# Attention, projection and the feed-forward stage ahead of them in shared blocks, with tile-level waits and a hand-made SBUF layout

## What was changed

Attention and projection become two classes whose engine programs are methods. The first sequence's two run in one block. The second sequence's two are appended to the engine programs of the first sequence's feed-forward block. Every tile stands at an address written by hand, and where two stages share an address the later writer waits for the semaphores of the earlier readers. Semaphores are cleared inside the feed-forward block, by POOL. Some work moves ahead:

- In the first feed-forward block POOL issues the loads of wv and of the first quarter of wq and wk after the cast of slice 26 of 32. SP loads the first four x tiles after slice 24. The layernorm of these four tiles (statistics, power, normalisation) is woven between the last slices.
- The x tiles for the projection are requested at query block 29 of 32, and no longer at the start of a block.
- The projection of a tile waits for the outputs that it reads: the first four tiles need query block 28 only. The last query block's reciprocal and scaling are moved on DVE, behind the statistics of projection tile 0.
- The column tile of the layernorm has four slots where it had two, and the statistics wait for the tile four back.

```diff
--- before.py
+++ after.py
...
-W1G_AT = 221152
+AT = {
+    "xqfm": 0, "ivfm": 32 << 10, "attn": 40 << 10, "wo": 72 << 10, "xn1": 88 << 10,
+    "wst": 120 << 10, "qk": 136 << 10, "vsb": 152 << 10, "pt": 188672, "sq": 196864,
+    "lnst": 198912, "one": 199232, "bnd": 199488, "wr8": 199680, "wf8": 201728, "wsum": 205824,
+    "xb": 88 << 10, "yq": 104 << 10, "xn2": 112 << 10, "qi": 136 << 10, "xqt": 140 << 10,
+    "p4st": 196864, "w1g": 198912,
+    "yi": 40 << 10, "sgb": 44 << 10, "acc": 46 << 10, "atmp": 50 << 10,
+    "m4": 55296, "kc": 55360, "stt": 55424, "mv": 55520, "vk": 55552,
+    "hb": 56 << 10, "hal": 65792, "s0": 66560, "accf": 70656, "fsb": 72 << 10, "x2b": 80 << 10,
+    "gact": 88 << 10, "w2q": 152 << 10, "s2": 188672,
+}
...
+    ctx.base = (nc.sbuf_base + 31) // 32 * 32
+    ctx.ps = [nc.alloc_psum_tensor(n, [128, c], F32) for n, c in (("psa", 1024), ("psb", 1024), ("psc", 2048))]
     _p0(ctx)
-    for s in range(SEQS):
-        if s:
-            _zero_semaphores(ctx)
-        _seq(ctx, s)
+    xqfm = [ctx.place(s, "xqfm", [128, DC * S], BF16) for s in range(SEQS)]
+    ivfm = [ctx.place(s, "ivfm", [128, S], F32) for s in range(SEQS)]
+    attn = [ctx.place(s, "attn", [128, DC * S], BF16) for s in range(SEQS)]
+    wo = [ctx.place(s, "wo", [128, DC * D], BF16) for s in range(SEQS)]
+    w1g = [ctx.place(s, "w1g", [128, 2 * 4096], F8) for s in range(SEQS)]
+    front = [Attention(ctx, s, xqfm[s], wo[s], attn[s], ivfm[s]) for s in range(SEQS)]
+    middle = [Projection(ctx, s, attn[s], wo[s], xqfm[s], ivfm[s], w1g[s], front[s]) for s in range(SEQS)]
+    with nc.Block() as blk:
+        first_half(blk, front[0], middle[0])
+    _p5_ffn(ctx, 0, xqfm[0], ivfm[0], w1g[0], front[1], middle[1])
+    _p5_ffn(ctx, 1, xqfm[1], ivfm[1], w1g[1], None, None)
     return nc
-def _zero_semaphores(ctx):
-    with ctx.nc.Block() as blk:
-        @blk.gpsimd
-        def _(g):
-            for sem in ctx.sems.values():
-                g.sem_clear(sem)
...
-def _seq(ctx, s):
-    nc = ctx.nc
-    with (
-        nc.sbuf_tensor(f"s{s}_xqfm", [128, DC * S], BF16) as xqfm,
-        nc.sbuf_tensor(f"s{s}_ivfm", [128, S], F32) as ivfm,
-    ):
-        with (
-            nc.sbuf_tensor(f"s{s}_attn", [128, DC * S], BF16) as attn,
-            nc.sbuf_tensor(f"s{s}_wo", [128, DC * D], BF16) as wo,
-        ):
-            with nc.sbuf_tensor(f"s{s}_xn1", [128, DC * S], BF16) as xn1:
-                wv = attn[:, DC * D:2 * DC * D]
-                _p3_attn(ctx, s, xn1, xqfm, wv, wo, attn, ivfm)
-            w1g = nc.alloc_sbuf_tensor_at(f"s{s}_w1g", [128, 2 * 4096], F8, offset=W1G_AT)
-            _p4_proj_ln(ctx, s, attn, wo, xqfm, ivfm, w1g)
-        _p5_ffn(ctx, s, xqfm, ivfm, w1g)
-def _p3_attn(ctx, s, xn1, wt, wv, wo, attn, ivr):
+def _attention(ctx, s, wt, wo, attn, ivr, parts):
...
+    EARLY = 4 if s else 0
+    wv = attn[:, DC * D:2 * DC * D]
...
+    def sync(sp, load_next):
+        def load_x(i):
+            if i == 4:
+                sp.wait_ge(wv_in, 16)
+            if i >= 4:
+                sp.wait_ge(xnd, i - 3)
+            sp.dma_start(xbuf(i), dr["x"][s, i * 128:(i + 1) * 128, :]
...
+        if s:
+            sp.wait_ge(slices, 24)
+        for i in range(NT):
+            load_x(i)
+        for b in range(32):
+            if b == 29:
+                sp.wait_ge(qk_done, 64)
+                load_next(sp)
+            move_sums(b)
...
+    def early_loads(g):
+        if s:
+            g.wait_ge(h_done, 64)
+            g.wait_ge(prod, 32)
+            g.wait_ge(side, 32)
+            g.wait_ge(edge, 32)
+            g.wait_ge(summed, 64)
+            g.wait_ge(max_tr, 4)
+        g.dma_start(wv.rearrange("p (dc he) -> p dc he", dc=DC),
+                    dr["wv_t"][:].rearrange("(dc p) he -> p dc he", p=128)
+                    ).then_inc(wv_in, 16)
+        load_qk(g, 0, 256, wqk_a)
+        g.memset(one16[:], 1.0).then_inc(ones_m)
+    def load_qk(g, c0, c1, done):
+        for i, name in enumerate(("wq_t", "wk_t")):
+            g.dma_start(
+                wt[:].rearrange("p (g dc he) -> p g dc he", g=2, dc=DC)[:, i, :, c0:c1],
+                dr[name][:, c0:c1].rearrange("(dc p) he -> p dc he", p=128)
+                ).then_inc(done, 16)
+    def powers(g, i0, i1):
+        for i in range(i0, i1):
+            g.wait_ge(stat, 4 * i + 4)
+            if i >= 4:
+                g.wait_ge(xnd, i - 3)
+            g.tensor_tensor(lncol(i, 15), lncol(i, 14), sb["nhalf"][:, 0:1],
+                            ALU.pow).then_inc(pw)
...
+        if s:
+            g.wait_ge(slices, 32)
+        g.memset(bass.AP(vsb, 64, [[VW, 128], [129, NT * NPAIR]]), 1.0).then_inc(ones_m)
+        powers(g, EARLY, NT)
+        load_qk(g, 256, D, wqk_b)
+        if s:
+            g.wait_ge(out_stored, 256)
+        g.dma_start(wo[:].rearrange("p (c d) -> p c d", c=DC),
+                    dr["wo_t"][:].rearrange("(c p) d -> p c d", p=128)).then_inc(wo_in, 16)
...
+    def tensor(t_):
...
+        def values(tt):
+            ps = scp[tt % 2]
+            t_.wait_ge(cp, tt + 1)
+            if tt >= 2:
+                t_.wait_ge(v_out, tt - 1)
+            elif s:
+                t_.wait_ge(f_copied, 8)
...
+    def last_outputs(v):
+        invert(v, 31)
+        scale(v, 31)
...
+    def scalar(a):
+        normed(a, EARLY, NT)
...
+        sp.wait_ge(mm, NT)
+        for stored in before.w_stored:
+            sp.wait_ge(stored, 256)
+        for P in range(2):
+            sp.dma_start(w1g[:, P * 4096:(P + 1) * 4096], dr["w1q8"][P]).then_inc(w1_in[P], 16)
...
+        t.wait_ge(before.wo_in, 16)
+        for i in range(NT + 5):
+            if i < NT:
+                if i % 4 == 0:
+                    t.wait_ge(before.nrm, 3 * (29 + i // 4))
+                if i >= 2:
+                    t.wait_ge(y1, i - 1)
+                    t.wait_ge(sta, 4 * (i - 2) + 2)
+                else:
+                    t.wait_ge(before.ex, 511 + i)
...
+            if i == 0:
+                before.last_outputs(v)
...
+def first_half(blk, front, middle):
+    @blk.sync
+    def _(sp):
+        front.sync(sp, middle.first_loads)
+        middle.sync(sp)
+    @blk.gpsimd
+    def _(g):
+        front.early_loads(g)
+        front.gpsimd(g)
+        middle.gpsimd(g)
+    @blk.tensor
+    def _(t):
+        front.tensor(t)
+        middle.tensor(t)
+    @blk.vector
+    def _(v):
+        front.vector(v)
+        middle.vector(v)
+    @blk.scalar
+    def _(a):
+        front.scalar(a)
+        middle.scalar(a)
...
+            if after:
+                after.sync(sp, middle.first_loads)
+                middle.sync(sp)
...
+            if after:
+                after.tensor(t)
+                middle.tensor(t)
...
+                if after and P == NP + 6:
+                    for i in range(after.early):
+                        after.stats(v, i)
+                if after and P == NP + 8:
+                    for i in range(after.early):
+                        after.offset(v, i)
+            if after:
+                after.vector(v)
+                middle.vector(v)
...
+                if after and P == NP + 9:
+                    after.normed(a, 0, after.early)
+            if after:
+                after.scalar(a)
+                middle.scalar(a)
...
+                if after and P == NP + 4:
+                    after.early_loads(g)
+                    for name, sem_ in ctx.sems.items():
+                        if name.startswith("p4_"):
+                            g.sem_clear(sem_)
+                if after and P == NP + 7:
+                    after.powers(g, 0, after.early)
+            if after:
+                after.gpsimd(g, out_st)
+                for name, sem_ in ctx.sems.items():
+                    if name.startswith("p5_"):
+                        g.sem_clear(sem_)
+                middle.gpsimd(g)
+            else:
+                g.wait_ge(out_st, 32 * NQ)
...
```

More of the change, by code:

```diff
@@ new lines, in gpsimd, with load_w, store_f8, bound_root @@
+    def gpsimd(g, out_stored=None):
+        def load_w(k):
+            if k < 2:
+                g.wait_ge(xnd, NT)
+            elif k < 34:
+                g.wait_ge(w_sum, k - 1)
+            else:
+                g.wait_ge(w_int, 2 * (k - 34) + 2)
+            u = k % 32
+            if u < 16:
+                src = dr["w1_t"][(u % 2) * 512:(u % 2) * 512 + 512,
+                                 (u // 2) * 512:(u // 2) * 512 + 512].rearrange(
+                                     "(dc p) c -> p dc c", p=128)
+                dst = raw(k).rearrange("p (dc c) -> p dc c", dc=4)
+            else:
+                src = dr["w2_t"][(u - 16) * 256:(u - 15) * 256, :].rearrange(
+                    "(c p) d -> p c d", p=128)
+                dst = raw(k).rearrange("p (c d) -> p c d", c=2)
+            g.dma_start(dst, src).then_inc(w_raw[k % 2], 16)
+        def store_f8(u):
+            g.wait_ge(w_int, 2 * u + 2)
+            if u >= 2:
```

(318 more changed lines are left out.)

852 lines of the change are left out of this document (242 added, 610 removed).

## The program it belongs to

```python
# x: 16 x 2048 x 1024, 16 heads of 64, hidden width 4096
x = x + _layernorm(attention(_layernorm(x)) @ wo.T + bo)      # softmax(q k^T / 8) v
x = x + _layernorm(ffn(_layernorm(x)))

def ffn(x):                       # bit_linear: activations rounded to 8 bits by row,
    h = bit_linear(x, w1)         # weights to -1, 0, 1 times one scale
    h = depthwise_conv1d(h, conv_w, conv_b)     # 3 taps along the tokens
    return bit_linear(silu(h), w2)
```

## Where the time went without the edit

| | |
|---|---|
| median of 3 runs | 2793.83 us (2788.49 to 2795.48) |
| the profiled execution | 2793.98 us, span 2792.1 us (slowest of 8 cores, 2766.6 to 2792.1) |
| busy share of the span | PE 87%, DVE 66%, ACT 65%, POOL 22% |
| 1320 to 1390 us (end of the first feed-forward) | PE 61.31 of 70 us busy, granted clock 0.98 |
| 1410 to 1440 us (seam of the two sequences) | PE 2.02 of 30 us busy, granted clock 0.50, DMA 0.53 |
| 1440 to 1480 us (values of the second sequence) | PE 29.00 of 40 us busy, granted clock 0.84, DMA 0.74 |
| 740 to 760 and 760 to 780 us (seam of attention and projection) | PE 9.41 and 12.92 of 20 us busy |

### Its profile

One profiled execution on the slowest core, in us unless ns is written; L12 is line 12 of the kernel. 1 busy time (PEld: TensorE's weight loads), 2 busy tenths in 40 slices (PEclk: granted clock), 3 DMA queues, 4 the chain that ended last, 5 costly groups with the idle time before them and its releaser, 6 DMA issues. The chain is left out here.

```text
span 2792.1 us, 38561 instructions; the slowest of 8 cores (2766.6 to 2792.1 us)
## 1 busy us (share of the span) xinstructions
PE 2423.6 (87%) x11618; PEld 934.4 (33%) x11618; DVE 1834.7 (66%) x2605; ACT 1811.3 (65%) x1814; POOL 609.1 (22%) x555
## 2 busy tenths in 40 slices
PE   5999999999676989999829999999996777999986
PEld 2422222222133434444414222222222343444432
DVE  4666777777576968787537455555544868787773
ACT  1388898888655945545111999999995667556431
POOL 1100002333354012233611000000001610223344
PEclk9999999999897999999969999999999989999998
DMA  7644343544344201211265100000002431122112
GB/s 159 128 116 119 117 136 115 154 145 159 124 152 166 69 31 69 83 64 42 76 150 108 26 16 12 16 16 16 16 16 75 152 130 53 53 68 68 61 61 75
DMA packets 76582, 238.33 MB, mean 85 GB/s; under 512 B 8032, under 2 KB 16352, under 8 KB 76128
## 3 DMA queue, kind: packets, MB, share of 16 engines
q0 software_dynamic: 41696, 126.36, 15.7%
q1 hardware_dynamic: 34688, 109.51, 12.1%
HBM read 210.94 MB, written 42.21 MB: 91 GB/s over the span
## 5 line engine op out<-in xcount | busy, mean ns | idle before, releaser
L632 ACT ACTIVATE s_pt<-s_sc,s_bnd 128x1024 bf16<-128x1024 f32 x1024 | 1097.0, 1119 | 166.4 <-PE s_sc L386 139.6
L401 PE MATMUL s_avp<-s_pt,s_vsb 128*65 128x512 bf16 (+1 forms) x2048 | 629.7, 385 | 37.4 <-DVE s_ivfm L530 32.6
L955 PE MATMUL s_hp<-s_xqfm,s_w1g 128*128 128x512 bf16 x2048 | 470.2, 385 | 18.1 <-DVE s_sgb L1106 10.8
L990 PE MATMUL s_fps<-s_w2q,s_gact 128*128 128x512 fp8e4 x2048 | 462.1, 386 | 20.5 <-POOL s_gact L1229 11.4
L386 PE MATMUL s_sc<-s_qk 64*128 64x512 bf16 x2048 | 403.4, 390 | 28.5 <-ACT s_pt L632 22.3
L1189 ACT ACTIVATE s_gact<-s_hb,cb_sb,cw_sb 128x512 bf16<-128x512 bf16 x256 | 187.5, 803 | 303.7 <-DVE s_hb L1050 303.7
L345 PE MATMUL s_qkp<-s_xn,s_xqfm 128*128 128x512 bf16 x1024 | 380.6, 393 | 4.4 <-DVE s_bnd L475 4.3
L1229 POOL CAST s_gact<-s_yi 128x1024 bf16<-128x1024 int16 x128 | 181.7, 1446 | 678.8 <-DVE s_yi L1114 678.8
L990 PEld LDWEIGHTS s_fps<-s_w2q,s_gact 128*128 128x128 bf16 x2048 | 203.1, 99 | 271.4 <-issue 39.7
L955 PEld LDWEIGHTS s_hp<-s_xqfm,s_w1g 128*128 128x128 fp8e4 x2048 | 197.4, 99 | 251.6 <-issue 32.2
L401 PEld LDWEIGHTS s_avp<-s_pt,s_vsb 128*65 128x65 bf16 (+1 forms) x2048 | 211.8, 110 | 202.3 <-issue 104.0
(11 more groups left out here) (118 smaller groups left out, 2458.7 us busy)
## 6 DMA issues: line engine op xcount, KB each, us to landing
s_wst<-w_t POOLq DMA_DIRECT2D x64, 1024.0 KB, 6.7
s_w1g<-w1q SPq DMA_DIRECT2D x64, 512.0 KB, 3.3
s_wst<-x SPq DMA_DIRECT2D x32, 512.0 KB, 4.2
s_ivfm<-sums SPq DMA_DIRECT2D x128, 128.0 KB, 3.0
s_xb<-x SPq DMA_DIRECT2D x32, 512.0 KB, 3.8
x2scr<-s_xb SPq DMA_DIRECT2D x32, 512.0 KB, 2.6
s_x2b<-x2scr POOLq DMA_DIRECT2D x16, 1024.0 KB, 5.3
out<-s_x2b POOLq DMA_DIRECT2D x32, 512.0 KB, 3.8
```

Source lines behind the costliest of these rows:

```text
L401: t_.matmul(acc[0:rows, h * 512:(h + 1) * 512], vsb[:, v0:v1], exps(t)[:, h * 512:(h + 1) * 512], start=(kt == 0), stop=(kt == NT - 1)).th ...
L632: a.activation(exps(t), scp[t % 2][:], AF.Exp, bias=small(p, 13)).then_inc(ex)
L955: ins = t.matmul(hps[h][:, (c - 2 * h) * 512:(c - 2 * h + 1) * 512], w1g[:, w0:w0 + 128], xqfm[:, x0:x0 + 512], start=(dc == 0), stop=(dc ...
L990: ins = t.matmul(fps[:, f0:f0 + 512], gact[:, g0:g0 + 128], w2q[:, c * D + nb * 512:c * D + (nb + 1) * 512], start=(c == 0), stop=(c == HC ...
```

## A guess before measuring

The prediction took the seams to be bound by a serial chain of loads, statistics and barriers, with PE idle. It summed -42 - 22 + 8 = -56 us, to about 2737 us, range 2715 to 2762.

## Measured

Change in run time: -2.4%.

The kernel takes 2727.6 us (median of three runs, 2721.9 to 2728.0) against 2793.8 us; the ratio is 0.9761, with a 95% interval of 0.9733 to 0.9789. Two further runs of it and one of before, in which one die ran at a visibly lower granted clock, are left out. The forecast was 2737 us, 2715 to 2762.

What follows compares the result with a forecast made beforehand.

Steps and rivals of the forecast that it cites:

- the seam of the two sequences: First feed-forward's end to second attention: second values tile at about 1415 us instead of 1457.87, some 42 us gone.
- the two passages from attention to projection: Tile 0's statistics fill the wait for spread sums; DVE starts tile 1 at about 765: 11 us, twice 22 us.
- 8 us given back: First feed-forward's tail: output store behind wv holds POOL 15 to 20 us, delays slice 29's cast; PE loses 8 us.
- What is left in that seam: Between the sequences: first copy waits for DVE's last feed-forward statistics, about 7 us, then the first values tile follows.
- a wait for the barrier: End of attention, before projection: PE's 14.98 us pause there was read as waiting for the barrier.
- The way to the other side, a falling granted clock: Second attention: 700 matmuls at a lower clock, 0.11 us more each, give about 2815 us; slower had chance 0.04.

## Review

### Why the prediction was right

The time fell from 2793.8 to 2727.6 us because three pauses of PE at the seams of the stages were filled or shortened: the seams hold 66.0 of the 66.3 us by which the mean span of the cores fell; the work inside the stages is the same (PE busy 2423.6 and 2426.4 us). The forecast was 2737 us, with 42 us from the seam of the two sequences, 22 us from the two passages from attention to projection, and 8 us given back.

- **The seam of the sequences, forecast 42 us: right in mechanism and size.** The stretch from the first feed-forward's last product to the second attention's first scores fell from 138.5 to 96.2 us. The main cause is the loads moved ahead: with only the loads of wv and the first quarter of wq and wk put back behind the feed-forward, 29.6 of the 42.3 us were lost, and PE stood 25.3 us for wv. The layernorm of four tiles woven into the feed-forward is the second part: with it alone put back, 14.5 us were lost. The two overlap, since the layernorm hides behind the load; with both put back 27.3 us were lost. The other 15.0 us stay with the shared block: POOL asks for the weights 14.6 us after PE's end where it had asked 26.7 us after it, and wv lands in 17.3 us where it had taken 20.3 (means of the 8 cores), with the first x tiles no longer loaded beside it. That part was found by subtraction and from the two timelines, not by putting the block end back alone.
- **What is left in that seam** is, as forecast, the vector engine's last feed-forward statistics: PE pauses 6.9 us, and the second values tile starts 14.1 us after the feed-forward, where 15.4 us were forecast.
- **The passage from attention to projection, forecast 11 us each: right.** The stretches fell by 11.2 and 12.5 us. The forecast called PE's pause of 15.0 us there a wait for the barrier. When the projection was made to wait for all outputs again, with the shared block kept, PE stood 13.3 us without any barrier, for the scaling of the last query block, and 11.3 and 9.5 us of the two stretches were lost. So it is the finer wait, and the reciprocal of the last query block moved behind tile 0's statistics, that pay (the two were put back together, not singly), and hardly the removed block end; some 3 us in the second sequence did not come back with that wait, and what they are stays open. A table load of 1.28 us ahead of the scalar engine's first activation in each projection is gone as well, and what it is worth was not tested.
- **The 8 us given back: the term that failed.** The forecast said that an output store, queued behind the early weight loads, would hold POOL for 15 to 20 us, delay the cast of slice 29 (the second of the last four) and cost PE 8 us. The store did hold POOL, for 11.6 us against 1.9 on the slowest core and 13.2 us at most. But PE came to that slice only about when its cast ended: on the slowest core the cast ended at 1361.8 us, and PE's last four slices, which began at 1354.85 us, took 28.0 us against 27.8 before. Over the 8 cores PE stood for this cast at most 0.2 us on seven and 1.7 us on one. The delay took up the slack and little more. Without this term the sum is -64 us, against -66 measured.
- **The way to the other side, a falling granted clock:** it came only in small. The forecast feared 78 us if 700 matmuls of the second attention ran at the lower clock. That stretch took 3.0 us longer (585.3 against 582.3). Within it the time at a granted clock of 0.50 rose from 3.2 to 7.6 us (means of the 8 cores): on every core the lower level comes once more, for 3.4 us, 3 to 5 us after the first scores. Ahead of it PE pauses 2.2 to 2.4 us for the first exponential, where it had paused 0.9 to 1.2: the scalar engine now loads its function table there, for 1.28 us, and had done so inside the seam, where PE stood anyway. The forecast had no term for this load. That pause and clock together make up the 3.0 us was not tested. Over the whole span the mean granted clock of the slowest core rose from 0.952 to 0.960.

The Trainium skill, page "DMA: Bandwidth & Descriptors", section "Two DMAs through the same engine are not ordered", says that the descriptors of one queue of a DMA engine start in order. The trace agrees: the store issued behind the three weight loads on POOL's queue kept the next load waiting 11.6 us, and with these loads alone put back behind the feed-forward 1.8 us. On the slowest core the three loads landed at 1350.4, 1353.3 and 1356.0 us, and the store's two halves after them, at 1357.3 and 1358.5 us.

### What to carry to other kernels

Where two stages meet, look for the longest thing that could have been requested earlier (here a weight load of 16 to 20 us) and ask when the memory it lands in is free; the barrier itself can be the smaller part (at most 15 of 42 us here). Count parts that hide behind one another once: the load and the layernorm were worth 29.6 and 14.5 us singly and 27.3 us together. Before charging a delay to the end, compare it with the slack of the engine that consumes the result: 10 us of extra waiting on POOL cost PE at most 0.2 us on seven cores here, and 1.7 us on the core where it was longest, so hardly anything was to spare.

### What the runs showed of the hardware

The granted clock falls in the pauses of such a seam, from its full level (1.00, 2.4 GHz) to the lower one (0.50, 1.2 GHz; a stretch that holds both shows a mean), and makes the first work after it dearer. In two stretches before, and then two after (columns: stretch, its length, busy us and instructions of PE, PEld, DVE, ACT and POOL, granted clock, DMA share, GB/s; a transfer counts in the stretch where it starts, so the share can pass 1):

```profile
1400.00:1430.00 30.00, 0.00 (x0) 0.00 (x0) 3.51 (x11) 3.98 (x3) 9.89 (x10) 0.58 0.18 64
1430.00:1460.00 30.00, 11.02 (x58) 5.68 (x59) 12.24 (x32) 7.48 (x6) 2.98 (x6) 0.63 1.05 216
```

```profile
1383.00:1413.00 30.00, 21.36 (x123) 10.63 (x121) 19.25 (x43) 9.21 (x7) 9.04 (x11) 0.89 0.38 129
1413.00:1453.00 40.00, 40.00 (x237) 20.19 (x236) 33.51 (x66) 9.93 (x8) 6.94 (x11) 1.00 0.23 66
```

Even after a pause of only 6.9 us the first sixteen values matmuls took 5.2 us and the next sixteen 3.6 us (granted clock 0.70 from 1391 to 1397 us and 1.00 from 1397 to 1401 us). With the weights' loads put back behind the feed-forward, after a pause of 25.3 us, two values tiles in a row took 6.1 us each (granted clock 0.59 from 1423 to 1430 us and 0.58 from 1434 to 1440 us).

The lower level also came after a short pause. In the kernel after, PE pauses 2.24 us for the first exponential behind the second attention's first scores, since the scalar engine (ACT) loads its function table just then. One us later the granted clock is 0.50 for 3.4 us, and 11 matmuls fall into them. In the kernel before this pause was 1.14 us (the table had been loaded at 1432.86 us, inside the seam); at the same distance from the first scores the granted clock is 1.00, and 17 matmuls fall into 3.4 us. ACT, PE and the stretch, after:

```profile
1479.83 1.28 ACT L660 ACT_TABLE_LOAD   x1 [29.37 <-PE psc L408]
1482.38 0.39 PE L408 MATMUL psc<-s_qk 64*128 64x512 bf16 x2 [2.24 <-ACT s_pt L660]
```

```profile
1483.40:1486.80 3.40, 3.40 (x11) 0.88 (x11) 0.00 (x0) 2.58 (x3) 0.00 (x0) 0.50 0.00 0
```

A core loads such a table six times before and four times after: the loads at the start of the two projections and in the seam are gone, and the one at the second attention's first exponential is new.

Also unexpected was how much the landing of wv in the seam differed: 15.7 us when it was requested inside the feed-forward (mean of the 8 cores, which go from 14.2 to 18.4), 18.4 us (15.9 to 19.5) when it was requested late, and 20.3 us (17.4 to 23.6) before, where four x tiles were loaded beside it. What of this is due to the loads beside it was not tested by itself.
